# Graph layer on one core: other load order, predicated rank copies, and a new split of the sorting columns

## The chip, the cores and the metric

The kernel runs on one core of a Trainium2 chip. The metric is the device time of one execution in microseconds (us). TensorE (PE) multiplies matrices, VectorE (DVE) and ScalarE (ACT) compute elementwise, GpSimd (POOL) computes elementwise and issues indirect transfers, and SyncE (SP) issues the loads and stores. The engines run their own instruction streams and meet at semaphores. Below, all times without a unit are microseconds.

## The reference

The input is a table x of 3125 nodes with 256 values and 50,000 edges (src, dst). The layer normalises the rows and adds two branches to x; then comes a mixture of experts with 16 experts, two for each node. Cut to what matters:

```python
xn = _layernorm(x, axis=-1)
def mlp(h): return jax.nn.relu(h @ w1 + b1) @ w2 + b2
agg = jax.ops.segment_sum(mlp(xn[col]), row, num_segments=N)   # row, col = src, dst
gnn = mlp(xn + agg)
qkv = (xn @ Wqkv.T + bqkv)                                     # 8 heads of 32
...
kv_mod = jnp.einsum('bhni,bhnj,bhne->bhije', kn, kn, vN)       # second-order terms
...
x = x + gnn + mix
x = x + ffn(_layernorm(x))
```

A message depends on its source row alone, so the kernel computes 3125 messages, not 50,000, stores them to memory, and later gathers them by edge. For that it needs the edges sorted by the tile of the target node: 416 columns of 128 slots, one bucket to a column.

## The kernel before, in words

Node n stands in partition n // 25, tile n % 25: 25 tiles (T) of 125 rows (P). Each engine's order is written out by hand; loops are unrolled or hardware loops.

**Start.** SyncE loads x in five blocks of five tiles (each cut into rows 0 to 111 and 112 to 124), one after the other: each block waits for the one before. Behind block 0 it issues src, dst, w1 and w2, and behind block 1 Wqkv, Wproj and seven small loads (`SMALL`, lines 502 to 505), five of them broadcasts to 125 rows. VectorE takes moments of tiles 0 to 4, ScalarE a root (line 746), VectorE normalises five tiles, waits for all small loads and splits the biases into three half-precision parts (`split_bias`, lines 1061 to 1070); then come the moments of the other 20 tiles, `encode` of the edges, and 25 counts of edges by bucket (line 1101). Behind the third group of five counts it waits for the second root and normalises tiles 5 to 9.

**Front.** For each of 25 tiles TensorE computes the hidden rows (line 1652), transposes the next tile (line 1628), projects to queries, keys and values with the bias (lines 1668, 1670), and makes the message (line 1678). ScalarE copies each result out of PSUM, normalises a row five tiles ahead (line 774), and squares the queries and keys of the tile before (line 759); GpSimd halves these squares four times and once more (`halve`, lines 634, 636) to get norms. There is one buffer of squares, so the squares of tile t wait for the halving of tile t - 1. GpSimd waits for all small loads ahead of its first halving.

**Sorting.** TensorE waits behind tile 4 for all counts. VectorE then gives each edge its place: in five waves of five buckets it marks the edges of a bucket (line 1133), scans for running numbers (line 1136), multiplies by the marks (line 1139) and adds to `pos` (line 1141), and turns `pos` into column and slot (lines 1142 to 1146). This is the key (`sort_key_ok`).

**Columns.** The sorted list is a product over 400 groups of 125 edges (`EC`), here called columns: VectorE makes a value row of 128 slots (`hot_d`, line 1155) and a slot row of 416 (`hot_q`, line 1156), and TensorE multiplies them into one bank (line 1638). Eight pairs of rows form a ring. `EARLY` = 112 columns are made in the last seven front tiles, 16 a tile; the rest in the key tiles, `PER` = 12 a tile. In the key tiles ScalarE makes every third value row in two steps, a squared distance (line 859) and a clipped ramp (line 850).

**Key tiles.** For 25 tiles GpSimd normalises the keys (lines 672, 673) and makes six of eight head products of 125 x 512 (line 678); ScalarE copies two heads to PSUM (line 828) and VectorE makes their products (line 1182). TensorE multiplies keys with values (lines 1726 to 1731) and the head products in two groups of four (line 1710); the columns stand between them. The last key tile has no columns: VectorE decodes the sorted list there. Then GpSimd gathers 416 columns of messages (line 693) while the queries are worked off; then come the second pass, the routing, 64 expert tiles and the last normalisation.

## Time and profile before

Runs: 1502.54 median of three, 1501.8 to 1506.15. Profiled execution: 1503.13, its span 1501.4.

| engine | busy us | share | instructions |
|---|---|---|---|
| TensorE (PE) | 1137.4 | 76% | 6668 |
| VectorE (DVE) | 941.4 | 63% | 2221 |
| ScalarE (ACT) | 466.4 | 31% | 1230 |
| GpSimd (POOL) | 915.9 | 61% | 993 |

The page also cuts the span into 40 slices of 37.5 us. VectorE stands at nine tenths or more from the second slice to the eleventh, that is until about 412 us, and at about half behind that. The shares of the whole span mix stages with different limits; a stage is read from busy time in its own stretch, and the price of an operation from the starts of neighbours in the timeline. An instruction's own duration can overlap with the next one's start.

### The profile page before, as it was taken

The page shows a single profiled execution, that of the slowest core. Times are in us where ns is not written, and L with a number is a line of the kernel's source. Part 1 is how long each engine was busy: PE and PEld are TensorE (multiplying, and loading weights), DVE is VectorE, ACT ScalarE, POOL GpSimd, SP SyncE. Part 2 cuts the span into 40 slices and gives each one's busy share as a digit, 9 for nine tenths or more (in the row PEclk, how much of TensorE's full clock was granted, in tenths as well). Part 3 has the DMA queues.
Part 4 walks back from the last instruction along what each step waited for, and adds up shares of the span by engine and source line. Part 5 has one row for each costly group of instructions (what it writes and reads, how often), then busy time and mean ns, then how long its engine had stood idle before and what let it go on. Part 6 is the DMA issues. An engine that isn't in the chain of part 4 may idle for free.

```text
span 1501.4 us, 24492 instructions
## 1 busy us (share of the span) xinstructions
PE 1137.4 (76%) x6668; PEld 791.4 (53%) x6669; DVE 941.4 (63%) x2221; ACT 466.4 (31%) x1230; POOL 915.9 (61%) x993
## 2 busy tenths in 40 slices
PE   3998869888856778777778777777892699999900
PEld 2665534333343545544445454455782599999800
DVE  4999989999964555555555555554357433433366
ACT  1454225555502223222222222322341133333312
POOL 4375249999976776776666666674002367855416
PEclk9999979999977988899988899989995799999955
DMA  6000000000023232333222333335661222222292
GB/s 159 22 25 21 14 9 1 0 0 0 0 74 88 85 94 86 90 88 90 88 87 89 90 115 119 112 91 57 186 211 55 99 70 71 70 70 70 63 246 95
DMA packets 50464, 116.25 MB, mean 77 GB/s; under 512 B 11117, under 2 KB 24909, under 8 KB 50288
## 3 DMA queue, kind: packets, MB, share of 16 engines
q0 software_dynamic: 26832, 74.54, 17.6%
q1 hardware_dynamic: 23584, 41.14, 9.3%
q8 instruction: 22, 0.36, 0.1%
q14 instruction: 26, 0.21, 0.0%
HBM read 97.65 MB, written 17.99 MB: 77 GB/s over the span
## 4 chain that ended last, share of the span: by engine, by line
PE 42%; issue 15%; DVE 13%; POOL 11%; another core or an unknown queue 8%; DMA 3%; DVEq 3%; ACT 2%; SPq 1%; POOLq 1%; ACTq 0%
PE bank L1764 11%; PE bank L2015 8%; PE bank L2026 7%; POOL big L678 5%; POOL big L634 4%; DVE node_buf L1229 3%; PE bank L1929 2%; DVEq L1229 2%; PE bank L1824 2%; DMA x_buf<-x 1%; PE bank L1816 1%; PE bank L1710 1%; DMA big<-xn_rows 1%; PE bank L1793 1%
## 5 line engine op out<-in xcount | busy, mean ns | idle before, releaser
L693 POOL DMA_INDIRECT big<-msg_rows,const x416 | 428.1, 1029 | 185.8 <-issue 101.3
L1229 DVE TENSOR_TENSOR node_buf<-node_buf,bank 125x256 f32 x416 | 174.6, 420 | 274.1 <-PE bank L1764 113.6
L1764 PE MATMUL bank<-big 128*128 128x256 f32 x832 | 254.2, 433 | 76.2 <-DVE node_buf L1229 53.5
L1764 PEld LDWEIGHTS bank<-big 128*128 128x128 f32 x832 | 159.5, 210 | 130.7 <-DVE node_buf L1229 66.5
L914 ACT ACTIVATE big<-bank 128x500 f32<-128x500 f32 (+1 forms) x208 | 110.6, 570 | 277.0 <-remote 206.3
L1156 DVE TENSOR_SCALAR big<-bank,big 125x416 bf16<-125x416 f16 x400 | 185.4, 482 | 0.0
L678 POOL TENSOR_TENSOR big<-big 125x512 f32<-125x512 f32 x150 | 170.5, 1174 | 4.9 <-POOL big L673 3.4
L1008 ACT ACTIVATE mid<-bank,const 128x128 f32<-128x128 f32 x256 | 73.3, 368 | 206.7 <-PE bank L2015 201.4
L1638 PE MATMUL bank<-big 125*128 125x416 bf16 x400 | 106.9, 351 | 31.8 <-DVE big L1156 21.5
L634 POOL TENSOR_TENSOR big<-big 125x256 f32<-125x256 f32 (+1 forms) x100 | 65.0, 650 | 107.9 <-ACT big L759 102.0
L2026 PE MATMUL bank<-big,mid 128*128 x512 | 121.0, 380 | 0.0
L727 POOL DMA_INDIRECT moe_rows<-mid,const x64 | 71.9, 1123 | 76.8 <-DVE mid L1545 73.6
L1155 DVE TENSOR_SCALAR big<-bank,big 125x128 f16<-125x128 f16 x304 | 101.4, 333 | 0.0
L2026 PEld LDWEIGHTS bank<-big,mid 128*128 128x128 f32 x512 | 92.3, 190 | 10.1 <-issue 0.2
L1638 PEld LDWEIGHTS bank<-big 125*128 125x128 f16 x400 | 37.1, 98 | 108.2 <-DVE big L1156 68.8
L1545 DVE TENSOR_TENSOR mid<-bank,node_buf 128x256 f32<-128x256 f32 x64 | 27.2, 425 | 92.0 <-PE bank L2026 80.6
L1816 PE MATMUL bank<-big,const 96*128 96x250 bf16 (+1 forms) x416 | 65.7, 283 | 24.0 <-ACT big L914 12.1
L718 POOL DMA_INDIRECT mid<-xn_rows,const x64 | 63.1, 987 | 27.2 <-issue 13.4
L1668 PE MATMUL bank<-mid,big 128*125 128x384 f32 x200 | 79.1, 521 | 0.0
L1824 PE MATMUL bank<-big 128*32 128x250 f32 (+1 forms) x832 | 71.3, 401 | 0.7 <-issue 0.4
L2015 PEld LDWEIGHTS bank<-mid 128*128 128x128 f32 x512 | 63.4, 195 | 1.6
L2015 PE MATMUL bank<-mid 128*128 128x128 f32 x512 | 63.5, 278 | 0.0
(302 smaller groups left out, 1973.5 us busy)
## 6 DMA issues: line engine op xcount, KB each, us to landing
big<-L_ffn_w SPq DMA_DIRECT2D x32, 512.0 KB
big<-msg_rows,const POOLq DMA_INDIRECT x416
big<-moe_rows SPq DMA_DIRECT2D x10, 560.0 KB
msg_rows<-big SPq DMA_DIRECT2D x25, 125.0 KB
xn_rows<-mid POOLq DMA_DIRECT2D x5, 625.0 KB, 6.0
x_buf<-x SPq DMA_DIRECT2D x5, 560.0 KB
big<-xn_rows SPq DMA_DIRECT2D x5, 560.0 KB
out<-big SPq DMA_DIRECT2D x5, 560.0 KB
```

The source lines that it names most:

```text
L634: chain.add(pool.tensor_tensor(part[:, :, 0:w], part[:, :, 0:w], part[:, :, w:2 * w], ALU.add))
L678: pool.tensor_tensor(pairs[:, h, :].rearrange("p (d i) -> p d i", i=DH), k[:, h, 0:DH].unsqueeze(1).broadcast_to([P, 16, DH]), windows(k[: ...
L693: pool.indirect_dma_start(msgs[n % (2 * GB)], None, msg_rows, bass.IndirectOffsetOnAxis(edge_idx[:, n:n + 1], 0)).then_inc(msgs_in[n % (2 ...
L914: act.activation(q_pairs[:, c % 2, 2 * b:2 * b + 2, 0:P * tiles], bview(2 + b, 2, P * tiles), ACT.Square).then_inc(s.q_pairs_ok, 1)
L1155: dve.tensor_scalar(hot_d, iota_ps[0:P, 0:128], col(slot_r), col(val_dst), ALU.is_equal, ALU.mult)
L1156: dve.tensor_scalar(hot_q, iota_ps[0:P, :], col(slot_q), col(pow_loc), ALU.is_equal, ALU.mult).then_inc(s.col_hot_ok, 1)
L1229: dve.tensor_tensor(rows, rows, agg_ps[2 * half + j][0:P, :], ALU.add).then_inc(s.agg_add, 1)
L1638: mm(sort_ps, hot_d, hot_q, skip_group_check=True, **group).then_inc(s.col_mm, 1)
L1764: mm(agg_ps[k % 4], hot_src[:, turn, k, :], msgs[slot], start=True, stop=True, skip_group_check=True).then_inc(s.agg_mm, 1)
L1824: last = mm(bank[g][32 * h:32 * h + 32, 0:P * tiles], kv[:, g, c, 32 * h:32 * h + 32], q_pairs[:, c % 2, h, 0:P * tiles], start=False, sto ...
L2015: last = mm(bview(2 + j % 2, 4, 128)[:, f, :], w1_turn[j % 2][:, FF * k + 128 * f:FF * k + 128 * f + 128], tokT[:, j % 2, k, :], start=k = ...
L2026: last = mm(bank[6 + j % 2][:, 0:D], hidT[:, j % 2, c, :], w[:, D * c:D * c + D], start=c == 0, stop=c == 3)
```

## The change

The diff, cut to its core:

```diff
-EARLY = 112
-PER = 12
+EARLY = 160
+PER = 10
+RING = 10
+FRONT_ACT = (2, 5, 8, 11, 14)
+KEY_ACT = (1, 3, 5, 7, 9)
...
-        col_hot = [(... ) for _ in range(8)]
+        col_hot = [(... ) for _ in range(RING)]
+        ranks = bank[1][0:P, 0:EC]
-        kd_ps = [bank[5 + i][0:P, 0:96]...(h=2) ...]
+        kd_ps = [bank[5 + i][0:P, 0:144]...(h=3) ...]
...
-        SMALL = [(bqkv_bc, bqkv.partition_broadcast(P)), (b2_bc, gnn_b2.partition_broadcast(P)),
-                 (bsum_bc, gnn_b2.partition_broadcast(P)), (bproj_bc, bproj.partition_broadcast(P)),
-                 (temp_t, temperature...partition_broadcast(P)),
+        three = lambda view: view[0:65:32]
+        EXTRA = [(bsum_bc, gnn_b2.partition_broadcast(P)), (bproj_bc, bproj.partition_broadcast(P)),
+                 (temp_t, temperature...partition_broadcast(P))]
+        SMALL = [(three(bqkv_bc), bqkv.partition_broadcast(3)), (three(b2_bc), gnn_b2.partition_broadcast(3)),
                  *[(gnn_b1T[:, k:k + 1], ...) for k in range(2)]]
             load_x(0)                                                          # SyncE
+            sp.dma_start(raw_w[:, 0:6, :], Wqkv...).then_inc(s.raw_in, 16)
+            sp.wait_ge(s.bias_zero, 1)
+            for view, dram in SMALL:
+                sp.dma_start(view, dram).then_inc(s.bias_in, 16)
+            sp.dma_start(w1_sb, ...).then_inc(s.gnn_in, 16)
+            sp.dma_start(raw_w[:, 6:8, :], Wproj...).then_inc(s.proj_in, 16)
+            sp.dma_start(w2_sb, ...).then_inc(s.gnn_in, 16)
             sp.dma_start(src_i, ...)
             sp.dma_start(dst_i, ...)
-            sp.dma_start(w1_sb, ...)
-            sp.dma_start(w2_sb, ...)
             for g in range(1, T // G):
                 sp.wait_ge(s.x_in, 32 * g)
                 load_x(g)
-                if g == 1:
-                    ...
+            for view, dram in EXTRA:
+                sp.dma_start(view, dram).then_inc(s.extra_in, 16)
-            pool.wait_ge(s.bias_in, 16 * len(SMALL))
+            pool.wait_ge(s.extra_in, 16 * len(EXTRA))
-                for h in range(6):                                             # GpSimd, key tile
+                for h in range(5):
+            def column_gap(n, buffer, i):                                      # ScalarE
+                if not at(i, range(RING)):
+                    act.wait_ge(s.col_mm, i - (RING - 1))
+                if not at(n, (0, 1)):
+                    act.wait_ge(s.col_val_ok, n - 1)
+                act.activation(col_gap[buffer], iota_r[0:P, :], ACT.Square,
+                               bias=neg_slot_r[:, bass.ds(i, 1)]).then_inc(s.col_gap_ok, 1)
+            def column_value(n, buffer, i, slot):
+                act.wait_ge(s.col_gap_ok, n + 1)
+                act.activation(col_hot[slot][1], col_gap[buffer], ACT.Relu, scale=neg_val[...],
+                               bias=val_dst[...]).then_inc(s.col_val_ok, 1)
+            def early(t, *picks):
+                first = T - EARLY // 16
+                todo = [(t + (k == 5) - first, k % 5) for k in picks if first <= t + (k == 5) < T]
+                todo = [(tile * 5 + k, tile * 16 + FRONT_ACT[k]) for tile, k in todo]
+                if todo and todo[0][0] == 0:
+                    act.wait_ge(s.sort_key_ok, 1)
+                for n, i in todo:
+                    column_gap(n, n % 2, i)
+                for n, i in todo:
+                    column_value(n, n % 2, i, i % RING)
             def front(g, rows_follow):
                 ...
+                    early(t, 1, 2)
                 ...
+                    early(t, 3)
                 ...
+                    early(t, 4)
                 ...
+                    early(t, 5)
                     if not at(t, (0,)):
                         squares(t - 1)
-                    if at(t, (2,)):
+                    if at(t, (3,)):
                         root(G, T, 2)
-            with act.Fori(1, T // G - 1) as g:
-                front(g, True)
-            front(T // G - 1, False)
+            for g in range(1, T // G):
+                front(g, g < T // G - 1)
-            def value_columns(t, turn):                    # four a key tile
+            def value_columns(t):                          # KEY_ACT, five a key tile
...
+            dve.memset(bias_bc[0:96, :], 0.0).then_inc(s.bias_zero, 1)         # VectorE
             moments(0, G)
             inverse(0, G, 1)
-            normalise(0)
+            normalise(0, 2)
             split_bias()
-            moments(G, T)
+            normalise(2, G)
             dve.wait_ge(s.edges_in, 32)
             ...
             encode()
+            moments(G, T)
-                if w == 2:
+                if w == 0:
                     inverse(G, T, 2)
                     ...
-                    normalise(1)
+                    normalise(G, 2 * G)
-            dve.wait_ge(s.preps, 1)
                 for j in range(G):
-                    last = dve.tensor_tensor_scan(wave_pos[:, j, :], ones..., wave_hot[:, j, :], off[...], ALU.mult, ALU.add)
-                step(last)
-                step(dve.tensor_tensor(wave_pos, wave_pos, wave_hot, ALU.mult))
-                for j in range(G):
-                    step(dve.tensor_tensor(pos, pos, wave_pos[:, j, :], ALU.add))
+                    step(dve.tensor_tensor_scan(ranks, ones..., wave_hot[:, j, :], off[...], ALU.mult, ALU.add))
+                    step(dve.copy_predicated(pos, wave_hot[:, j, :].bitcast(I16), ranks))
-                    if not (share and c % 3 == 2):         # columns: who makes the value row
+                    if (place + c) % per not in on_act:
-                for j in range(2):                         # VectorE, key tile
+                for j, (lo, hi) in enumerate(((0, 4), (4, 7), (7, 10))):
-                        columns(..., PER // 2, True)
+                        columns(t * PER + EARLY + lo, lo, hi - lo, PER, KEY_ACT)
                     pair_product(t, turn, j)
+                    lo, hi = ((0, 3), (3, 5), (5, 8), (8, 10))[n]              # TensorE, key tile
+                        columns(t * PER + EARLY + lo, lo, hi - lo, ...)
```

The bias rows are now loaded into partitions 0, 32 and 64 of rows that VectorE has cleared; the broadcasts to 125 rows that only GpSimd and the norms need come last (`EXTRA`). Scans write to PSUM (`ranks`, in the bank that the columns use later), and a predicated copy puts the marked numbers into `pos`; every scan and copy waits for the operation in front. The front has 160 columns in ten tiles (15 to 24), the key tiles ten each. The ring holds ten pairs of rows, and ScalarE makes the value rows of columns 2, 5, 8, 11 and 14 of a front tile and of 1, 3, 5, 7 and 9 of a key tile. TensorE's transpose in tile 0 moves ahead of its wait for the split biases. In a key tile GpSimd makes five head products, VectorE three.

## Rows read from the trace of the kernel before

**Rows 1.** Busy time by engine (PE, PEld, DVE, ACT, POOL) in a stretch of key tiles.

```profile
260.00:300.00 40.00, 34.54 (x204) 15.21 (x200) 40.00 (x111) 21.12 (x63) 39.18 (x42) 1.00 0.00 0
```

**Rows 2.** Timeline of VectorE (start, duration): first column, ninth of tile 24, first key.

```profile
132.95 0.34 DVE L1155 TENSOR_SCALAR big<-bank,big 125x128 f16<-125x128 f16 x1
...
204.04 0.33 DVE L1155 TENSOR_SCALAR big<-bank,big 125x128 f16<-125x128 f16 x1
...
218.82 0.32 DVE L1155 TENSOR_SCALAR big<-bank,big 125x128 f16<-125x128 f16 x1
```

**Rows 3.** Timeline of VectorE: first sorting wave, second's start, end of the waves.

```profile
66.52 0.96 DVE L1133 TENSOR_SCALAR big<-big 125x400 f16<-125x400 f16 x5
67.52 5.26 DVE L1136 TENSOR_TENSOR_SCAN big<-const,big 125x400 f32<-125x400 f32 x5
72.81 2.35 DVE L1139 TENSOR_TENSOR big<-big 125x2000 f32<-125x2000 f32 x1
75.19 3.47 DVE L1141 TENSOR_TENSOR big<-big 125x400 f32<-125x400 f32 x5
78.70 1.34 DVE L1133 TENSOR_SCALAR big<-big 125x400 f16<-125x400 f16 x5
...
130.18 0.37 DVE L1142 TENSOR_SCALAR big<-big 125x400 f32<-125x400 f32 x1
```

**Rows 4.** Timeline of VectorE in half a key tile.

```profile
250.39 0.66 DVE L1182 TENSOR_TENSOR big<-big,bank 125x512 f32<-125x512 f32 x1
250.98 0.33 DVE L1155 TENSOR_SCALAR big<-bank,big 125x128 f16<-125x128 f16 x1
251.24 0.47 DVE L1156 TENSOR_SCALAR big<-bank,big 125x416 bf16<-125x416 f16 x1
251.64 0.32 DVE L1155 TENSOR_SCALAR big<-bank,big 125x128 f16<-125x128 f16 x1
...
254.41 0.67 DVE L1182 TENSOR_TENSOR big<-big,bank 125x512 f32<-125x512 f32 x1
```

**Rows 5.** Timeline of GpSimd in the key tiles: head products of two tiles.

```profile
235.39 6.80 POOL L678 TENSOR_TENSOR big<-big 125x512 f32<-125x512 f32 x6 [0.16 <-POOL big L673]
...
243.30 6.82 POOL L678 TENSOR_TENSOR big<-big 125x512 f32<-125x512 f32 x6 [0.16 <-POOL big L673]
```

**Rows 6.** ScalarE's groups in key tiles: busy, mean ns, idle before, releasers.

```profile
L850 ACT ACTIVATE big<-big 125x128 f16<-125x128 f16 x96 | 43.7, 479 | 0.0
L859 ACT ACTIVATE big<-const,big 125x128 f16<-125x128 f16 x96 | 35.7, 395 | 58.9 <-PE bank L1638 54.7 <-ACT big L850 4.1
```

**Rows 7.** Timeline of VectorE: bias split, second inverse, counts behind it and the last.

```profile
26.30 0.69 DVE L1065 CAST big<-mid 96x1024 bf16<-96x1024 f32 x1 [12.08 <-DMA const<-L_gnn_b]
...
55.89 0.28 DVE L1050 RECIPROCAL const<-const 125x20 f32<-125x20 f32 x1
...
57.92 0.56 DVE L1101 TENSOR_SCALAR_CACHE_REDUCE big<-big 125x400 f16<-125x400 f16 x1
...
62.94 0.08 DVE L1101 DVE_READ_ACCUMULATOR big<-big 125x1 f32 x1
```

**Rows 8.** Busy time in two stretches of the start (last: clock, DMA share, GB/s).

```profile
12.00:14.00 2.00, 0.00 (x0) 0.00 (x0) 2.00 (x3) 0.00 (x1) 1.71 (x3) 1.00 1.09 246
...
19.00:20.00 1.00, 1.00 (x7) 1.00 (x6) 0.00 (x0) 0.81 (x4) 0.00 (x0) 1.00 0.32 124
```

**Rows 9.** Chain of waits: one block of x, start and us.

```profile
28.44 4.64 DMA x_buf<-x
```

**Rows 10.** Timeline of GpSimd: the add behind the small loads, the first halving.

```profile
26.35 1.22 POOL L626 TENSOR_TENSOR mid<-mid,big 125x256 f32<-125x256 f32 x1 [9.04 <-DMA const<-L_gnn_b]
...
44.27 2.57 POOL L634 TENSOR_TENSOR big<-big 125x256 f32<-125x256 f32 x4 [15.52 <-ACT big L759]
```

**Rows 11.** Timeline of TensorE: hidden rows of tiles 5 and 15.

```profile
64.30 1.16 PE L1652 MATMUL bank<-big,mid 128*128 128x125 f32 x8
...
117.00 1.05 PE L1652 MATMUL bank<-big,mid 128*128 128x125 f32 x8
```

More of the change, by code:

```diff
@@ L95, in __init__ @@
         self.raw_in = sem("raw_in")
+        self.proj_in = sem("proj_in")
+        self.extra_in = sem("extra_in")
+        self.bias_zero = sem("bias_zero")
         self.bias_in = sem("bias_in")
@@ L379, in program @@
         b.at = sorting
-        col_hot = [(b.take([NQ], BF16, parts=P), b.take([128], F16, parts=P)) for _ in range(8)]
+        col_hot = [(b.take([NQ], BF16, parts=P), b.take([128], F16, parts=P)) for _ in range(RING)]
         col_gap = [b.take([128], F16, parts=P) for _ in range(2)]
@@ L387, in program @@
         slot_pair = big[:, sorting + NQ * 5:sorting + NQ * 6]
-        assert b.at + D <= after
-        b.at = sort_end = after
+        b.at = sort_end = max(after, b.at)
         norm = b.take([T, 2 * H], parts=P)
@@ L520, in _ @@
                 load_x(g)
-                if g == 1:
-                    sp.dma_start(raw_w[:, 0:6, :], Wqkv.rearrange("(k p) c -> p k c", p=128)).then_inc(s.raw_in, 16)
-                    sp.dma_start(raw_w[:, 6:8, :], Wproj.rearrange("(k p) c -> p k c", p=128)).then_inc(s.raw_in, 16)
-                    for view, dram in SMALL:
-                        sp.dma_start(view, dram).then_inc(s.bias_in, 16)
+            for view, dram in EXTRA:
+                sp.dma_start(view, dram).then_inc(s.extra_in, 16)
             with sp.Fori(0, T // G) as g:
@@ L1135, in _ @@
                 for j in range(G):
-                    last = dve.tensor_tensor_scan(wave_pos[:, j, :], ones[0:P, 0:1].broadcast_to([P, EC]), wave_hot[:, j, :],
-                                                  off[:, w * G + j:w * G + j + 1], ALU.mult, ALU.add)
-                step(last)
-                step(dve.tensor_tensor(wave_pos, wave_pos, wave_hot, ALU.mult))
-                for j in range(G):
-                    step(dve.tensor_tensor(pos, pos, wave_pos[:, j, :], ALU.add))
+                    step(dve.tensor_tensor_scan(ranks, ones[0:P, 0:1].broadcast_to([P, EC]), wave_hot[:, j, :],
+                                                off[:, w * G + j:w * G + j + 1], ALU.mult, ALU.add))
+                    step(dve.copy_predicated(pos, wave_hot[:, j, :].bitcast(I16), ranks))
             step(dve.tensor_scalar(slot_q, pos, -half, 1.0 / SLOT, ALU.add, ALU.mult))
@@ L1146, in _, with columns @@
             dve.tensor_scalar(neg_slot_r, slot_r, -1.0, None, ALU.mult).then_inc(s.sort_key_ok, 1)
-            def columns(first, ring, count, share=False):
+            def columns(first, place, count, per, on_act):
                 for c in range(count):
-                    hot_q, hot_d = col_hot[(ring + c) % 8]
+                    hot_q, hot_d = col_hot[(place + c) % RING]
                     col = lambda a: a[:, bass.ds(first + c, 1)]
-                    if not (isinstance(first, int) and first + c < 8):
-                        dve.wait_ge(s.col_mm, first + c - 7)
-                    if not (share and c % 3 == 2):
+                    if not (isinstance(first, int) and first + c < RING):
+                        dve.wait_ge(s.col_mm, first + c - (RING - 1))
+                    if (place + c) % per not in on_act:
                         dve.tensor_scalar(hot_d, iota_ps[0:P, 0:128], col(slot_r), col(val_dst), ALU.is_equal, ALU.mult)
@@ L1629, in transpose_rows, with columns @@
                 last.then_inc(s.xnT_mm, 1)
-            def columns(first, ring, count, shared={}):
+            def columns(first, place, count, values):
                 for c in range(count):
-                    hot_q, hot_d = col_hot[(ring + c) % 8]
+                    hot_q, hot_d = col_hot[(place + c) % RING]
                     pe.wait_ge(s.col_hot_ok, first + c + 1)
-                    if c in shared:
-                        pe.wait_ge(s.col_val_ok, shared[c])
+                    if c in values:
+                        pe.wait_ge(s.col_val_ok, values[c])
                     group = dict(start=at(first, (0,)) and c == 0, stop=at(first, (EC - count,)) and c == count - 1)
@@ L1641, in early @@
                 if t >= T - EARLY // 16:
-                    columns((t - T) * 16 + EARLY + 4 * step, 4 * step, 4)
+                    first = (t - T) * 16 + EARLY + 4 * step
+                    columns(first, first, 4, {c - 4 * step: first // 16 * 5 + n + 1 for n, c in enumerate(FRONT_ACT)})
             def front(g):
@@ L1705, in heads @@
             def heads(t, turn, g):
-                pe.wait_ge(s.pairs_ok, t * 6 + (6 if g else 4))
+                pe.wait_ge(s.pairs_ok, t * 5 + (5 if g else 4))
                 if g:
-                    pe.wait_ge(s.pairs_too_ok, t * 2 + 2)
+                    pe.wait_ge(s.pairs_too_ok, t * 3 + 3)
                 for h in range(4):
@@ L1719, in some_columns @@
                 def some_columns(n):
+                    lo, hi = ((0, 3), (3, 5), (5, 8), (8, 10))[n]
                     if not last_one:
-                        columns(t * PER + EARLY + 3 * n, EARLY + PER * turn + 3 * n, 3, {2: t * 4 + n + 1})
+                        columns(t * PER + EARLY + lo, lo, hi - lo, {c - lo: 50 + t * 5 + k + 1 for k, c in enumerate(KEY_ACT)})
                 pe.wait_ge(s.k_row_ok, t + 1)
```

64 lines of the change are left out of this document (29 added, 35 removed).

## The prediction

> **What bounds the kernel now.** I read the busy shares in slices first: VectorE is nearly full from the second slice to the eleventh, until about 412 us, and everything that the change touches lies before 420 us. Behind that come the gathers, the mix, the second pass and the experts; they start from the sorted list and from the last key tile, so a shift there is carried to the end whole. The chain of waits names GpSimd and "issue" for this part, so I checked it against busy time by stretch: in 40 us of key tiles VectorE is busy 40.00, GpSimd 39.18, TensorE 34.54, ScalarE 21.12 [rows 1]. VectorE has no gap at all; GpSimd is a close second. The timelines then give the prices of single operations. Three VectorE stages stand one behind the other: the start and the counts (to 66.5), five sorting waves (to 130.2), then columns, first in the last seven front tiles (from 132.95), then in 24 key tiles (from 218.82) [rows 2, 3].
>
> **Key tiles.** A half tile runs from one head product to the next in 4.02 (250.39 to 254.41), so a tile takes 8.04 [rows 4]. From starts in the same rows: a value row 0.26, a slot row 0.40, a head product 0.59. Check: 8 x 0.26 + 12 x 0.40 + 2 x 0.59 = 8.06. After: ten columns, five of their value rows on ScalarE, three head products: 5 x 0.26 + 10 x 0.40 + 3 x 0.59 = 7.07. That is 0.99 less in 24 tiles, 23.8; from the measured 8.04 it is 0.97, 23.3, which I take. Tile 24 has no columns and one product more, +0.6. Sum **-22.7**.
> Does VectorE stay the bound? GpSimd's tile is 243.30 - 235.39 = 7.91, its six products 6.80 of it, 1.13 each [rows 5]; with five it is 6.78, under 7.07, and it may run ahead. ScalarE pays 0.40 + 0.48 a column [rows 6], 4.4 for five, and about 1.3 for its copies: 5.7. TensorE loses two columns and is under 6.9 (34.54 / 40 x 8.04). The new wait on VectorE's own path is that each tile's first head product needs TensorE's second head group of the tile before, which needs VectorE's third product. That group takes about 1.1 and 0.2 to start; four columns, 2.1, lie in between and hide it. If that cover went, it would cost up to 1.3 a tile. The ring of ten holds a whole tile, so a slot is free once the same column of the tile before is through TensorE; ScalarE's 54.7 of waiting on columns [rows 6] should mostly go, which is worth nothing by itself.
>
> **Columns in the front.** From the first column to the ninth of tile 24 VectorE takes 204.04 - 132.95 = 71.1 for 104 columns and the norms, and from there to the first key column 14.8 (TensorE's last projection, squares, halvings, roots) [rows 2]. The last is a chain through four engines that the change leaves as it is. 104 x 0.655 = 68.1, so the norms and rest are 3.0. After: 152 columns; of 16, eleven with both rows and five with the slot row only, (11 x 0.26 + 16 x 0.40) / 16 = 0.579, so 88.0. The stage grows by 88.0 - 68.1 = **+19.9** for 48 columns more.
> ScalarE's five columns a tile, 4.4, join about 3.5 of its own front work: 7.9 of 9.3, so it fits as a sum. As a loop it is tighter: the value rows wait for the tile's hidden rows on ScalarE, TensorE's columns wait for them, the projection behind those columns, and ScalarE's next copies for that. With busy times of the trace I get 8.7 to 9.2 a tile, against 9.26 on VectorE. I take it as hidden, barely.
>
> **Sorting waves.** Before, a wave multiplies (72.81 to 75.19, 2.4) and adds five times (3.5) [rows 3]: 5.9. After, five predicated copies, each behind its own scan. No row shows a predicated copy. Ends: 0.19, a one-input 400-wide operation of half words (0.96 for five), and 1.05, a scan (5.26 for five) [rows 3]; below nothing it can't be, since it is an instruction more. The nearest row is the add, also 400 wide with two tensors and a wait: 0.70. I take 0.70. Each scan now is waited for; an unwaited operation starts 0.07 before the one in front ends [rows 4], and with the semaphore I take 0.10 for that. 5 x 0.70 + 5 x 0.10 = 4.0, 1.9 less a wave, 9.4 in five: 63.7 (66.52 to 130.18) becomes 54.3.
> The Trainium skill (VectorE: DVE Perf Modes, "The DRAIN you can't avoid") says that a semaphore behind each operation costs nothing extra; rows 4 speak against it. By that rule the sum would be 2.5 lower.
> The Trainium skill (SBUF — State Buffer, "Who interferes with whom") says that a VectorE instruction with one SBUF input outside the two-port modes leaves GpSimd alone. A copy that reads its ranks from PSUM would then not be stretched as the adds are; at 0.60 instead of 0.70 the sum would again be 2.5 lower. No run here shows it.
>
> **The start.** Now VectorE waits 12.1 for the last small load and splits the biases at 26.30 [rows 7]. Those broadcasts are cut from 125 rows to three and moved ahead, so that wait goes; what is late next? Loads at full rate move 246 GB/s; loads of 125 rows alone keep 0.32 of the engines and 124 GB/s [rows 8]. Ahead of the second x block stand 2.21 MB (x, Wqkv, w1, Wproj, w2): 9.0, from 2 to 11; src and dst, 0.40 MB in 125 rows, 3.2: 14.2; the block itself 2.6: 16.8; three more at 4.6 [rows 9]: 30.6. SyncE's new wait for the memset costs nothing: VectorE clears the rows first of all, 1.1 at most, while SyncE still issues x and Wqkv; were it late, all these loads would be. VectorE: split done near 18, encode near 26, statistics near 34, first counts near 37.
> Then the new wait. Three broadcasts of 125 rows are issued behind the last x block (after 26), 0.25 MB at 124 GB/s, in by 33. GpSimd waits for them before its first halving; they are its only gate, and squares, halvings and the second root queue behind. Its add, 1.2 [rows 10], and its scale, 1.1, end at 35.4; halving of tile 0, 2.9 (2.6 [rows 10] and the last step): 38.3; ScalarE's squares of tile 1, 0.6; halving 2.9: 42; squares of tile 2 and the root, now in tile 3, 0.9: 43. VectorE stands from 37 to 43 for that root. Inverse and five rows 2.0, twenty counts at 5.0 for ten, 3.6 to the first wave [rows 3, 7]: 58.7 instead of 66.5, 7.8 earlier. Without the stand it would be about 53; with the broadcasts late by 5, 64.
> The keys are ready at 58.7 + 54.3 + 2.8 = 115.8 instead of 132.95: **-17.1**. TensorE gets to tile 15 at 117.00 - 64.30 = 52.7 [rows 11] after its fifth tile, which starts 2.2 ahead of the waves: 109.2. So it waits 6.6 for the keys, and ScalarE with it; VectorE decides.
>
> **Sum.** -22.7 + 19.9 - 17.1 = -19.9. The profiled execution took 1503.13 (span 1501.4 and 1.7 around it), 0.6 over the median of the runs, 1502.54; 1503.1 - 19.9 = **1483**.
>
> **Rivals.**
> 1. The predicated copy costs what a scan does, 1.05 and a wait of 0.10, so 25 x 0.45 = 11 more: 1494. For it: the scan is the other operation here that is not one result a cycle. Against: a copy carries nothing from element to element.
> 2. VectorE is no longer the bound of a key tile: TensorE's order (two head groups, ten columns, each behind its own wait) or the head round trip sets some 7.5 to 7.6 a tile. 24 x 0.5 = 12 more: 1495. For it: TensorE is busy 6.9 of 8.04 now. Against: it mostly waits for columns there.
> 3. The front's loop through ScalarE becomes the bound; this one can end slower. Place: value rows in front tiles 15 to 24. Price: a wait as ScalarE has now in the key tiles, 54.7 / 24 = 2.3 a tile [rows 6], once or twice in the loop of 8.9. Once, 11.2 instead of 9.26, +19: 1502, no change. Twice, 13.5, +42: 1525. It decides from 9.26, and the kernel is slower than before from 11.3 a tile. Against: the ring of ten lets VectorE run ahead through the projection.
> 4. The broadcasts land early or GpSimd's chain is short, so that VectorE hardly stands at the root: 5 to 8 less, 1476.
> That the change does not do what it says I exclude: each count of operations is written out in it.
>
> **Numbers.** Forecast 0.58, rival 1 0.13, rival 2 0.12, rival 3 0.12 (0.05 no change, 0.07 slower), rival 4 0.05. A measurement of this kernel tells 0.3%, 4.5 us, from no change. Faster 0.58 + 0.13 + 0.12 + 0.05 = 0.88, same 0.05, slower 0.07. Unknown costs: the copy from 0.19 to 1.05 gives -13 to +11, the start 5 either way, a key tile up to +12. Range 1470 to 1498; rival 3 is mostly left out. The likeliest case alone: 1475 to 1491.
>
> **What would show it.** Head products 7.07 a tile apart on average and VectorE busy 40 of 40 in a key stretch; else rival 2, and the releaser of VectorE's idle time names it. First column near 116; predicated copies 0.6 to 0.8. Front tiles 15 to 24 at 9.3; VectorE idle there on columns is rival 3. VectorE idle some 6 before the second inverse, released by ScalarE's root. First key column near 222 (218.8 + 19.9 - 17.1), the sorted list done near 399. The prediction is wrong if the stretch behind the sorted list changes its own length, or if the first column comes after 125.

## The result and the profile after

The changed kernel takes 1480.4 (median of eight, 1479.04 to 1482.39), the kernel before 1505.25 beside it (median of eight, 1501.8 to 1507.37): the ratio is 0.9839, 95% interval 0.9827 to 0.9852. 1483 was forecast, with a range of 1470 to 1498. The profiled execution took 1481.75 with a span of 1480.1; the one before 1503.13, so these two differ by 21.4, and the sums below are made against that. The medians of eight differ by 24.9, where 19.9 was forecast.

| VectorE, us from the span's start | before | forecast | after |
|---|---|---|---|
| sorting waves start | 66.52 | 58.7 | 58.67 |
| waves done | 130.18 | 113.0 | 108.41 |
| first column | 132.95 | 115.8 | 110.51 |
| first key column | 218.82 | 221.6 | 217.58 |
| gathers start, behind the sorted list | 420.00 | 400.1 | 396.66 |
| gathers to the end of the execution | 1083.1 | 1083.1 | 1085.1 |

The three terms of the forecast, read from this: key tiles and the list behind them -22.1 (201.2 became 179.1; -22.7 forecast), columns in the front +21.2 (85.9 became 107.1; +19.9), keys ready -22.4 (-17.1). These make -23.3. The stretch behind is 2.0 longer, which makes -21.4.

The timeline of VectorE in the changed kernel (start and duration in us), from the mark of the first wave to the mark of the second, answers to [rows 3]:

```profile
58.67 0.96 DVE L1158 TENSOR_SCALAR big<-big 125x400 f16<-125x400 f16 x5
59.67 1.06 DVE L1161 TENSOR_TENSOR_SCAN bank<-const,big 125x400 f32<-125x400 f32 x1
60.76 0.60 DVE L1163 COPY_PREDICATED big<-big,bank 125x400 f32<-125x400 int16 x1
61.40 1.06 DVE L1161 TENSOR_TENSOR_SCAN bank<-const,big 125x400 f32<-125x400 f32 x1
...
68.34 1.06 DVE L1158 TENSOR_SCALAR big<-big 125x400 f16<-125x400 f16 x5
...
108.41 0.37 DVE L1164 TENSOR_SCALAR big<-big 125x400 f32<-125x400 f32 x1
```

A scan takes 1.09 to the start of its copy, the copy 0.64 to the next scan: 1.73 for the pair. A first wave is 9.67 long (12.18 in [rows 3]), and five of them 49.7 (63.7).

The same view in a key tile, from one tile's first head product (L1204) to the next tile's, with the three products of a tile, answers to [rows 4]:

```profile
249.66 0.69 DVE L1204 TENSOR_TENSOR big<-big,bank 125x512 f32<-125x512 f32 x1
...
251.97 0.69 DVE L1204 TENSOR_TENSOR big<-big,bank 125x512 f32<-125x512 f32 x1
...
254.03 0.69 DVE L1204 TENSOR_TENSOR big<-big,bank 125x512 f32<-125x512 f32 x1
...
256.74 0.69 DVE L1204 TENSOR_TENSOR big<-big,bank 125x512 f32<-125x512 f32 x1
```

A tile takes 7.08. GpSimd's timeline beside it, two tiles, in brackets the idle time ahead of the instruction and what ended it, answers to [rows 5]:

```profile
302.24 5.68 POOL L688 TENSOR_TENSOR big<-big 125x512 f32<-125x512 f32 x5 [0.47 <-PE bank L1734]
...
309.31 5.68 POOL L688 TENSOR_TENSOR big<-big 125x512 f32<-125x512 f32 x5 [0.45 <-PE bank L1734]
```

Five products take 5.68 and the tile 7.07: GpSimd now waits 0.46 a tile for a group of heads, which waits for VectorE. Busy time by engine in 226 to 386 (TensorE, its weight loads, VectorE, ScalarE, GpSimd) answers to [rows 1], the busy shares of TensorE and GpSimd times 7.08 being 6.4 and 6.7 a tile:

```profile
226.00:386.00 160.00, 145.72 (x874) 65.48 (x870) 158.41 (x404) 112.47 (x317) 151.45 (x160) 1.00 0.00 0
```

From 217.6 to 389 VectorE has one wait, in the second tile (view of waits by line: us in total, times, longest):

```profile
DVE big L1204 <- PE bank L1734: 1.6, 1, 1.6
```

24 x 7.08 and this 1.6 are the 171.5 from the first key column to the decoding of the list.

### The profile page after: what moved, and what is told of

Same layout as the page of the kernel before. It is cut to its first block, busy times and chain, and to the rows that moved or that the text cites. A ratio compares the mean times of both kernels' runs of the same rounds, so it can differ in the third digit from the quotient of the medians.

```text
span 1480.1 us, 24559 instructions
## 1 busy us (share of the span) xinstructions
PE 1138.5 (77%) x6668; PEld 795.8 (54%) x6669; DVE 921.9 (62%) x2168; ACT 523.2 (35%) x1378; POOL 875.0 (59%) x968
## 4 chain that ended last, share of the span: by engine, by line
PE 46%; issue 16%; DVE 12%; POOL 10%; another core or an unknown queue 6%; DMA 3%; DVEq 3%; ACT 2%; SPq 1%; POOLq 1%; ACTq 0%
PE bank L1789 13%; PE bank L2040 8%; PE bank L2051 7%; POOL big L688 4%; POOL big L644 4%; DVE node_buf L1251 3%; PE bank L1849 2%; PE bank L1841 2%; PE bank L1954 2%; DVEq L1251 2%; DMA big<-xn_rows 1%; PE bank L1734 1%; PE bank L1823 1%; DMA x_buf<-x 1%
## 5 line engine op out<-in xcount | busy, mean ns | idle before, releaser
L1789 PE MATMUL bank<-big 128*128 128x256 f32 x832 | 260.7, 442 | 58.6 <-DVE node_buf L1251 38.0
L1789 PEld LDWEIGHTS bank<-big 128*128 128x128 f32 x832 | 164.4, 217 | 114.4 <-DVE node_buf L1251 56.5
L688 POOL TENSOR_TENSOR big<-big 125x512 f32<-125x512 f32 x125 | 142.2, 1174 | 10.9 <-PE bank L1734 9.8
L644 POOL TENSOR_TENSOR big<-big 125x256 f32<-125x256 f32 (+1 forms) x100 | 55.5, 555 | 113.9 <-ACT big L769 108.0
L1841 PE MATMUL bank<-big,const 96*128 96x250 bf16 (+1 forms) x416 | 69.7, 296 | 20.2 <-issue 12.1
L1567 DVE TENSOR_TENSOR mid<-bank,node_buf 128x256 f32<-128x256 f32 x64 | 27.2, 425 | 91.4 <-PE bank L2051 78.7
L786 ACT ACTIVATE big<-big 125x128 f16<-125x128 f16 x170 | 78.7, 482 | 1.0
L1177 DVE TENSOR_SCALAR big<-bank,big 125x128 f16<-125x128 f16 x230 | 78.7, 342 | 0.0
L921 ACT ACTIVATE big<-bank 96x1000 bf16<-96x1000 bf16 (+1 forms) x26 | 25.2, 968 | 132.8 <-remote 101.9
```

The costliest lines, as they stand in the source:

```text
L644: chain.add(pool.tensor_tensor(part[:, :, 0:w], part[:, :, 0:w], part[:, :, w:2 * w], ALU.add))
L688: pool.tensor_tensor(pairs[:, h, :].rearrange("p (d i) -> p d i", i=DH), k[:, h, 0:DH].unsqueeze(1).broadcast_to([P, 16, DH]), windows(k[: ...
L1789: mm(agg_ps[k % 4], hot_src[:, turn, k, :], msgs[slot], start=True, stop=True, skip_group_check=True).then_inc(s.agg_mm, 1)
L1841: last = mm(bview(2 + b, 2, w)[:, h % 2, :], sel[0:96, c, :], qT[:, g, w * h:w * h + w], start=True, stop=True, skip_group_check=True)
```

## The experiments

Kernels of one group ran beside the kernel before on one chip: e1 to e4 beside 1511.05, e5 to e8 beside 1504.49, e9 to e11 beside 1504.06. Times of different groups are compared by their ratio to it, and by the profiles up to the gathers.

| | ratio (95%) | waves start | first column | gathers start | behind |
|---|---|---|---|---|---|
| after | 0.9839 (0.9827 to 0.9852) | 58.7 | 110.5 | 396.7 | 1083.4 |
| e1 old waves | 0.9941 (0.992 to 0.9962) | 59.0 | 123.6 | 408.5 | 1093.5 |
| e2 ranks in SBUF | 0.9884 (0.9856 to 0.9912) | 58.3 | 114.1 | 400.7 | 1090.8 |
| e3 six and two products | 0.9982 (0.9968 to 0.9997) | 58.6 | 110.7 | 417.1 | 1090.2 |
| e4 bias add later | 0.9846 (0.9824 to 0.9869) | 57.7 | 111.0 | 397.6 | 1091.1 |
| e5 e4 and root sooner | 0.9806 (0.9776 to 0.9836) | 54.1 | 106.0 | 391.6 | 1084.1 |
| e6 six values a key tile | 0.9804 (0.9768 to 0.9839) | 59.6 | 111.3 | 392.4 | 1079.7 |
| e7 seven values a front tile | 0.9844 (0.9817 to 0.9871) | 59.2 | 112.7 | 397.7 | 1081.9 |
| e8 columns in the gap | 0.9839 (0.9803 to 0.9874) | 58.9 | 112.0 | 398.5 | 1077.5 |
| e9 after again | 0.9823 (0.979 to 0.9856) | 58.6 | 110.7 | 396.5 | 1085.8 |
| e10 e5 and e6 | 0.9759 (0.9735 to 0.9784) | 53.4 | 105.4 | 386.2 | 1081.1 |
| e11 e5 and TensorE late | 0.9815 (0.9785 to 0.9844) | 53.4 | 107.1 | 392.5 | 1082.5 |

The last column is the span less the start of the gathers. The code there is the same in every row, and it comes out at 1077.5 to 1093.5; before it was 1081.4.

### e1: the old sorting waves

```diff
-step(dve.tensor_tensor_scan(ranks, ..., wave_hot[:, j, :], ...))
-step(dve.copy_predicated(pos, wave_hot[:, j, :].bitcast(I16), ranks))
+last = dve.tensor_tensor_scan(wave_pos[:, j, :], ..., wave_hot[:, j, :], ...)
...
+step(last)
+step(dve.tensor_tensor(wave_pos, wave_pos, wave_hot, ALU.mult))
+step(dve.tensor_tensor(pos, pos, wave_pos[:, j, :], ALU.add))      # five times
```

> The changed kernel with the sorting waves of before (scans into SBUF, one multiplication of 2000, five adds). Theory (VectorE alone decides when the keys are ready): the five waves take 63.7 us as before instead of 49.7, the first column comes at 124.5 instead of 110.5, nothing gives it back: 1480.4 + 14.0 = 1494. Rival (the front is bound by TensorE and ScalarE, which at 110.7 reach tile 15 no earlier than the keys; VectorE's delay is partly made good behind it): the first key column moves by 6 at most, 1486.

The five waves took 62.5, the first column came 13.1 later and the gathers 11.8 later; the ratio rose by 0.0102, 15 us, of which the stretch behind holds some part. The theory holds: what VectorE saves in the waves goes to the end, nearly whole; 1.3 was given back. The rival's 6 is excluded.

### e2: ranks in SBUF

```diff
-step(dve.tensor_tensor_scan(ranks, ...
-step(dve.copy_predicated(pos, wave_hot[:, j, :].bitcast(I16), ranks))
+step(dve.tensor_tensor_scan(wave_pos[:, j, :], ...
+step(dve.copy_predicated(pos, wave_hot[:, j, :].bitcast(I16), wave_pos[:, j, :]))
```

> The changed kernel with the scans' ranks written to and copied from SBUF instead of PSUM; all else the same. Theory (the copy costs 0.607 in every one of its 25 executions because its ranks come from PSUM; from SBUF it is stretched beside GpSimd's halvings as the adds of before were, 0.69 in the mean, up to 1.0): copies 0.68 to 0.72, the halvings longer (0.65 in the mean instead of 0.555), waves 52 to 53.5 instead of 49.7, 1483 to 1484. Rival (the copy costs what it does wherever the ranks lie): copies 0.60 to 0.62, waves 49.7, 1480.4. By the Trainium skill (SBUF — State Buffer, Who interferes with whom) two SBUF inputs would contend with GpSimd, one would not; that is the theory's side.

One line of each kernel, the copies alone (durations in ns: shortest/median/longest; first and last start in us). After:

```profile
L1163 DVE COPY_PREDICATED big<-big,bank x25: 602/608/612, 60.8 to 107.8; 125x400 f32<-125x400 int16 x25
```

With ranks in SBUF:

```profile
L1164 DVE COPY_PREDICATED big<-big x25: 606/618/1016, 60.4 to 111.4; 125x400 f32<-125x400 int16 x25
```

The groups of VectorE during the waves show the means. After:

```profile
L1161 DVE TENSOR_TENSOR_SCAN bank<-const,big 125x400 f32<-125x400 f32 x25 | 27.4, 1096 | 0.9
L1163 DVE COPY_PREDICATED big<-big,bank 125x400 f32<-125x400 int16 x25 | 15.2, 607 | 0.9
L1158 DVE TENSOR_SCALAR big<-big 125x400 f16<-125x400 f16 x25 | 5.2, 273 | 0.2
```

With ranks in SBUF:

```profile
L1162 DVE TENSOR_TENSOR_SCAN big<-const,big 125x400 f32<-125x400 f32 x25 | 28.2, 1128 | 0.9
L1164 DVE COPY_PREDICATED big<-big 125x400 f32<-125x400 int16 x25 | 17.3, 691 | 0.9
L1159 DVE TENSOR_SCALAR big<-big 125x400 f16<-125x400 f16 x25 | 6.3, 318 | 0.2
```

Alone, the copy costs 0.61 from either memory. With the ranks in SBUF, beside GpSimd's halvings, four copies are stretched to 0.72 and four to 1.0. With the ranks in PSUM none is: in the ten kernels of this document that have them there, 250 copies take 600 to 621 ns. So the place of the ranks is worth 25 x 0.084 = 2.1 for the copies, and that is shown. The waves as a whole are 4.0 longer and the gathers come 4.0 later; of this, 0.8 for the scans and 1.1 for the marks are not shown to belong to the edit, as five waves take 49.6 to 51.5 among the ten kernels whose waves are the same. The theory's 0.68 to 0.72 for a copy holds, and the rival's 0.60 to 0.62 is excluded. The Trainium skill (SBUF — State Buffer, Who interferes with whom) has it that only a VectorE instruction which needs the port shared with GpSimd contends with it; the two lines of copies agree, 612 ns at the longest against 1016. GpSimd's mean halving in the waves hardly changed, 716 ns after and 738 here, so that this half of the expectation missed.

### e3: six and two head products

```diff
-for h in range(5):                     # GpSimd
+for h in range(6):
...
-for j, (lo, hi) in enumerate(((0, 4), (4, 7), (7, 10))):   # VectorE: one product behind each
+for j, (lo, hi) in enumerate(((0, 5), (5, 10))):
```

> The changed kernel with the head products of a key tile split as before: GpSimd six, VectorE two. Theory (VectorE is the bound at 7.07 to 7.15 a tile only because GpSimd has five products; with six GpSimd's tile of 7.9 is the longest): key tiles 7.9 us, 24 x 0.76 = 18 more, 1498.5; VectorE shows gaps released by TensorE's heads. Rival (VectorE alone decides, GpSimd may fall behind or has slack): 0.59 less a tile, 24 x 0.59 = 14 less, 1466.

The gathers came 20.4 later. GpSimd's timeline has two tiles 7.90 apart:

```profile
305.09 6.79 POOL L688 TENSOR_TENSOR big<-big 125x512 f32<-125x512 f32 x6 [0.17 <-POOL big L683]
...
312.99 6.79 POOL L688 TENSOR_TENSOR big<-big 125x512 f32<-125x512 f32 x6 [0.16 <-POOL big L683]
```

VectorE's head products in 226 to 408 (busy us, mean ns, then idle us ahead of them and its releasers):

```profile
L1204 DVE TENSOR_TENSOR big<-big,bank 125x512 f32<-125x512 f32 x46 | 31.4, 682 | 28.7 <-ACT bank L865 26.2 <-PE bank L1734 2.5
```

VectorE has less to do and stands 28.7. The theory's 7.9 a tile holds, but not the releaser that it named: VectorE waits for ScalarE's copy of two heads, which waits for GpSimd's keys, and hardly for TensorE. From the first key column to the gathers it took 199.6, against 201.2 in the kernel before, so taking two columns out of a key tile was worth little until a product moved from GpSimd to VectorE with it.

### e4 and e5: what VectorE stands for at the second root

e4:

```diff
-pool.wait_ge(s.extra_in, 16 * len(EXTRA))     # with the add and the scale behind it
 ...
 front(0)                                      # halvings
+pool.wait_ge(s.extra_in, 16 * len(EXTRA))     # with the add and the scale behind it
```

> The changed kernel with GpSimd's wait for the three broadcasts of 125 rows, and the add and scale behind it, moved behind the halvings of the first five tiles but one group (0 to 2). Theory (VectorE's stand of 4.6 at the second root is set by this wait, through halvings and squares): ScalarE reaches the root about 38, VectorE stands under 1 us, the waves start near 54.7, TensorE's front moves with them, 1480.4 - 4 = 1476.5. Rival (TensorE's tiles of 5.0 from tile 5 to tile 15 decide when columns start, as it reached tile 15 at 110.7 and the keys were ready at 110.5): the waves start earlier but the first column does not pay it back, 1480.

e5, beside that:

```diff
-if at(t, (3,)):
+if at(t, (2,)):
     root(G, T, 2)
```

> e4 with ScalarE's second root put at the end of its tile 2 instead of tile 3, nothing else. e4 had left a stand of 3.77 us where 0 to 1 was expected: the root came at 40.94, right behind ScalarE's third squares, at the pace of TensorE's tiles of 5.0. Theory (the root's place in ScalarE's order sets it, once GpSimd's wait is gone): ScalarE is at the end of tile 2 at 36.0, VectorE's statistics are done at 35.2, so the root ends before the first five counts do (37.6): stand 0 to 0.3, waves from 54.0, first column near 106.5 (110.5 before it), sorted list 4 to 4.6 earlier than in the changed kernel, 391.5, ratio 0.981. Rival (TensorE's tiles from 5 to 15 decide when the columns start): waves from 54, first column near 106.5 too, but VectorE then waits for TensorE in tile 15 and the first key column moves by under 1.5 us, ratio 0.983 to 0.984.

The second inverse (L1075) on VectorE, after:

```profile
42.31 0.28 DVE L1075 RECIPROCAL const<-const 125x20 f32<-125x20 f32 x1 [4.59 <-ACT const L756]
```

in e4:

```profile
41.35 0.28 DVE L1075 RECIPROCAL const<-const 125x20 f32<-125x20 f32 x1 [3.77 <-ACT const L756]
```

and in e5, where nothing is waited for:

```profile
38.04 0.28 DVE L1075 RECIPROCAL const<-const 125x20 f32<-125x20 f32 x1
```

In e4 the theory missed. Its rival came close in time, but not for its reason: the waves hardly started earlier. The wait for the broadcasts is worth 0.8 of the 4.6, and why is seen in ScalarE's timeline of e4:

```profile
35.42 0.62 ACT L769 ACTIVATE big<-big 125x512 f32<-125x512 f32 x1
...
39.16 0.87 ACT L819 ACTIVATE big<-bank 125x384 f32<-125x384 f32 x2 [2.24 <-PE bank L1693]
40.14 0.38 ACT L826 ACTIVATE big<-bank 125x256 f32<-125x256 f32 x1
40.42 0.62 ACT L769 ACTIVATE big<-big 125x512 f32<-125x512 f32 x1
40.94 0.30 ACT L756 ACTIVATE const<-const 125x20 f32<-125x20 f32 x1
```

The root stands behind ScalarE's copies of tile 3, and these come at TensorE's pace of 5.0 a tile (35.42 to 40.42 from squares to squares). A tile sooner, in e5, the stand is gone. The first key column came 4.9 earlier, so its rival (under 1.5) is excluded, and the gathers came 5.1 earlier, a little more than expected. The ratio is 0.0033 lower, though the two intervals overlap. With the root in tile 3, two gates lay within a microsecond of each other (41.91 and 40.94 for the root's start), and only the later one shows in a profile.

The root a tile sooner without e4's edit was not run. ScalarE's timeline of the changed kernel allows an estimate:

```profile
38.16 0.63 ACT L769 ACTIVATE big<-big 125x512 f32<-125x512 f32 x1 [3.74 <-POOL big L646]
```

This row is the squares of tile 1, which the root follows by 0.5 in e5. Put there, it would start at about 38.7 instead of 41.91, and some 3.2 of the 4.6 would go by this edit alone, where e4's alone took 0.8.

### e6: six value rows of a key tile on ScalarE

```diff
-KEY_ACT = (1, 3, 5, 7, 9)
+KEY_ACT = (1, 3, 4, 6, 7, 9)
 ...
```

> The changed kernel with six of a key tile's ten value rows on ScalarE instead of five, so VectorE makes four. Theory (VectorE is the bound of a key tile, the others have 0.3 or more to spare): 0.255 less a tile, 24 tiles in 6.1 less, sorted list at 389.6 instead of 395.7, ratio 0.980. Rival (GpSimd's tile, 6.7 to 6.8, or TensorE's, 6.5 busy, is as long as VectorE's new 6.85): tiles of 7.0, 3 less or nothing, VectorE shows idle time released by TensorE's heads or ScalarE's copies; ratio 0.982 to 0.984.

A tile went from 7.08 to 6.82, as calculated (299.49 to 306.31 in VectorE's timeline):

```profile
299.49 0.68 DVE L1204 TENSOR_TENSOR big<-big,bank 125x512 f32<-125x512 f32 x1
...
306.31 0.67 DVE L1204 TENSOR_TENSOR big<-big,bank 125x512 f32<-125x512 f32 x1
```

The gathers came 4.2 earlier, though the first key column had come 0.8 later: 5.0 of the 6.1. VectorE stays the bound from tile to tile; the rival of a second engine at 7.0 is excluded. GpSimd's own sum, 6.6 to 6.7 a tile, is now the next.

### e7: seven value rows of a front tile on ScalarE

```diff
-FRONT_ACT = (2, 5, 8, 11, 14)
+FRONT_ACT = (1, 3, 5, 7, 10, 12, 14)
 ...
```

> The changed kernel with seven of a front tile's sixteen value rows on ScalarE instead of five. This is rival 3 of the prediction put to the test. If ScalarE's loop in the front has room (it waits 23.7 of the 83 us of these tiles, all for TensorE's projection): a tile is 0.51 shorter on VectorE, 8.7 instead of 9.21, 10 tiles give 5.1 less, first key column at 212.5, ratio 0.980. If it is hidden barely, as the prediction has it (8.7 to 9.2 a tile in the loop, and two value rows more are 1.76 more in it): tiles of 9.5 to 10.9, VectorE idle on ScalarE's and TensorE's columns, 3 to 17 us more, ratio 0.986 to 0.995.

From the first column to the last norms it took 104.8, against 105.7 after: 0.9 was gained, not the 5.1 of a loop with room, nor were 3 to 17 lost. (That the first column came 2.2 later here lies within the spread of this stage: in kernels with the same waves, from their start to the first column, it is 51.7 to 53.8.) VectorE's timeline shows why, the first column of two tiles:

```profile
150.06 0.34 DVE L1177 TENSOR_SCALAR big<-bank,big 125x128 f16<-125x128 f16 x1 [0.79 <-PE bank L1660]
...
159.69 0.34 DVE L1177 TENSOR_SCALAR big<-bank,big 125x128 f16<-125x128 f16 x1 [0.79 <-PE bank L1660]
```

A tile takes 9.63 (9.21 after), with VectorE waiting for a free place in the ring. The loop through ScalarE and TensorE is real and was the bound here from the fourth tile on; the first three still ran at VectorE's pace, 8.70 each. With five rows it is hidden: in 140 to 190 VectorE is busy 50.00 of 50 after, 45.62 in e7.

### e8: columns in the gap behind the front

```diff
 columns(EARLY - 16, EARLY - 16, 16, 16, FRONT_ACT)
+columns(EARLY, 0, 4, PER, KEY_ACT)
 ...
 dve.wait_ge(s.sort_rows_ok, 4)
+columns(EARLY + 4, 4, 6, PER, KEY_ACT)
 norms(T - G, T, 2)
 ...
-if not at(t, (T - 1,)):                # key tiles
+if not at(t, (0, T - 1)):
```

> The changed kernel with the ten columns of key tile 0 put where VectorE stands behind the front (3.4 us for TensorE's last columns, 3.7 us for ScalarE's last roots): four ahead of the counting of filled buckets, six ahead of the last norms. Theory (VectorE has the only work of this stretch that sets the end; the chain of squares, halvings and roots beside it keeps its length): the last norms stay at 216.3, key tile 1's first column comes 4 to 5 earlier, sorted list at 391 to 392 instead of 395.7, ratio 0.981. Rival (GpSimd's features and head products of tile 0 start only when they did, and VectorE's first products wait for TensorE's heads): the gain is taken back in the first tiles, under 1.5 us left, ratio 0.983.

The gathers came 1.8 later than after, 1.5 of which the first column was late already. The gain was taken back at once (VectorE's timeline):

```profile
224.76 0.34 DVE L1177 TENSOR_SCALAR big<-bank,big 125x128 f16<-125x128 f16 x1 [3.21 <-PE bank L1662]
...
230.28 0.69 DVE L1206 TENSOR_TENSOR big<-big,bank 125x512 f32<-125x512 f32 x1 [3.31 <-PE bank L1736]
```

GpSimd's first head products start behind the last halving, at 219.30 here and at 217.59 after; TensorE holds its columns behind them, and the ring is full. The rival was right: idle time of the bounding engine is worth filling only if what it waits for next comes earlier too.

### e9, e10 and e11

e9 is the changed kernel again; e10 has the edits of e5 and e6; e11 is e5 with

```diff
-for f in range(2):
+for f in (0, 1, 0, 1) if at(g, (1,)) else range(2):     # hidden rows of tiles 5 to 9 twice
```

> The changed kernel itself, unaltered, beside the next two: it shows how far the stretches come out alike in two executions. All theories: first column 110.5, first key column 217.6, gathers from 396.7, each within 1; ratio to the kernel before 0.984. The stretch behind the sorted list was 1081.4 us before and 1083.4 after in the first two profiles; if these 2 us belong to the change, it is again 1083 to 1084 on this chip; if it is the spread of that stretch (it was 1077.5 to 1084.1 in e5 to e8, whose code behind the list is the same), it is anything from 1077 to 1094.

> e5 and e6 together: GpSimd's wait for the broadcasts behind its first halvings, the second root at the end of ScalarE's tile 2, and six of ten value rows of a key tile on ScalarE. Theory (both save time of the one engine that sets the end up to the sorted list, in stages one behind the other, so they add): gathers start at 396.7 - 5.1 - 4.9 = 386.7, ratio 0.9839 - 10/1505 = 0.977. Rival (GpSimd, at 6.7 a tile against VectorE's 6.82, starts its products no earlier than before and holds the tiles): half of e6's gain stays, gathers at 389, ratio 0.979.

> e5 with TensorE made late: in tiles 5 to 9 it computes the hidden rows twice (four matmuls more a tile, about 1.0 us, 5.0 in all), so that it reaches tile 15 at 110.9 while the keys are ready at 106.0 as in e5. Theory (VectorE decides; TensorE may be late at tile 15 by the ring's ten columns, 5.8 us, and catches up, since it waits 20 of the 83 us of these tiles for columns): VectorE stops for 0 to 1 in tile 15, first key column and gathers within 1.5 of e5's (213 and 391.6), ratio 0.981. Rival (the pace of TensorE sets the start of the columns; the cut in the sorting waves was worth only what TensorE's earlier arrival allowed): everything from the first key column on 4 to 5 later, ratio 0.984.

In e9 every stage up to the gathers came within 0.2 of the first profile of after, and the stretch behind was 1085.8. Over all runs that stretch varies by 16, so the 2.0 is not shown to belong to the change.

e10 takes 1468.47, 11.8 less than e9 beside it, and the gathers start 10.3 earlier: the two gains add, and it is faster than both kernels. Its key tiles are full on VectorE and nearly so on GpSimd (busy time by engine in 226 to 376: TensorE, its weight loads, VectorE, ScalarE, GpSimd):

```profile
226.00:376.00 150.00, 141.04 (x846) 62.59 (x838) 150.00 (x375) 126.99 (x352) 146.28 (x156) 1.00 0.00 0
```

e11 came out as its theory has it, but as a weaker test than planned. A tile of 6 to 9 took 5.89 instead of 5.00 (58.12 to 64.01 from message to message). Tile 5, behind TensorE's wait for the counts, took 7.76, no longer than the 7.78 in e5; the granted clock in it was 0.76 here and 0.64 there. So 3.6 were added and not 5.0. The hidden rows of tile 15 end at 108.7, 1.6 after the first column instead of the 5 intended. From the first column to the gathers it took 285.4, in e5 285.6. So TensorE may be 1.6 late there at no cost; how much more is open.

## Why the prediction came out as it did

**Key tiles: right, to 0.01 a tile.** 7.07 was forecast and 7.08 is measured. The one-tile start-up of 1.6 was left out. Rival 2 (7.5 to 7.6 a tile) did not happen, and e6 shows that even at 6.82 nothing else binds. e3 shows the condition: GpSimd at six products would have cost 20.

**Columns in the front: right, 1.3 too small.** A tile of 16 takes 9.21 (9.26 forecast). From the first column to the ninth of tile 24 it is 91.4 (91.0). From there to the first key column it is 15.7, where the 14.8 of [rows 2] was carried over. That the ring of ten lets VectorE run two columns further ahead of TensorE's last tile, 1.2, fits; no run tested it.

**Keys ready: the right mechanism, 5.3 too small.** The start came at 58.67 against 58.7, though not by the steps as sized: the counts ran about when forecast (35.2 to 37.7), the stand ended at 42.3 instead of 43 and was 4.6 instead of 6, and from its end to the first wave it took 16.4 instead of 15.7. That these cancel is luck. No run put the old load order back, so the earlier start is read from the two traces alone. Of the 5.3, 0.7 lie behind the waves (2.1 to the first column, where 2.8 was carried over), and 4.6 in the waves, which took 49.7 instead of 54.3:
- the copy starts the next scan after 0.64, not 0.70: 25 x 0.06 = 1.5;
- a scan followed by its copy costs 1.09, not 1.15: 1.5;
- the waves of before were 63.7 - 5 x 12.18 = 2.8 longer than five first waves, and the forecast kept all of it. After, it is 49.7 - 5 x 9.67 = 1.4. Why it fell is open: it is 1.3 to 3.1 in the ten kernels with these waves.

These make 4.4 of 4.6. The two prices were too high because the first wave of [rows 3], from which both were read, was itself stretched. In the last wave of e1 scans and adds run undisturbed:

```profile
111.31 4.82 DVE L1162 TENSOR_TENSOR_SCAN big<-const,big 125x400 f32<-125x400 f32 x5
...
118.44 3.02 DVE L1167 TENSOR_TENSOR big<-big 125x400 f32<-125x400 f32 x5
```

Five adds take 3.02 here and 3.47 in [rows 3], five scans 4.82 and 5.26. From start to start an undisturbed add is 0.61, and an undisturbed scan with no wait behind it 0.95, as four such steps and a last scan of 1.03 make 4.82. With its wait a scan costs 1.09: the wait adds 0.14, more than the 0.10 of the forecast. The rule of the Trainium skill (VectorE: DVE Perf Modes, The DRAIN you can't avoid), by which a semaphore costs nothing extra, does not fit these scans. This last wave of e1 takes 11.3 in all (110.23 to 121.49), so the waves of before held about 63.7 - 5 x 11.3 = 7 of stretch. Of the 14.0 that the new waves save, some 8 are cheaper operations and some 6 less stretch. That the stretch comes from GpSimd's halvings is argued: in e1 they end at 111.4, just as the undisturbed scans begin, and e2 shows it for the copies by the place of their operand. No run took the halvings away.

Rival 1, a copy as dear as a scan, is excluded by 612 ns at the longest, and e1 shows that the saving went to the end.

**TensorE at tile 15: near in time by luck, wrong in slack.** 109.2 was forecast, and the hidden rows of that tile start at 109.73. Two misses cancel in this: tile 5 took 8.1 instead of the 5.1 of before (see the last section), and the nine tiles behind it 45.0 instead of 47.6. And since the waves were faster than forecast, it waits 0.5 for the first column, not 6.6 (TensorE's timeline):

```profile
109.73 1.05 PE L1675 MATMUL bank<-big,mid 128*128 128x125 f32 x8
111.31 0.35 PE L1660 MATMUL bank<-big 125*128 125x416 bf16 x1 [0.52 <-DVE big L1178]
```

**The step that failed is the price of the stand at the second root.** The chain was followed in the right order: GpSimd's scale ended at 35.6 (35.4 forecast), its halving of tile 0 at 38.0 (38.3), the root at 42.2 (43). The first of these is near by luck: GpSimd's add started at 34.5, when the last broadcast was in (33 forecast), and add and scale took 1.1 instead of 2.3. But what is late next was not asked. "Without the stand it would be about 53", and rival 4's 5 to 8 for early broadcasts, took this chain for the only one. Taking its gate away gave 0.9 at the waves' start (e4), since TensorE's pace with the root in tile 3 was a second gate close behind; with the root a tile sooner too, the waves start at 54.1 (e5), still 1 behind the 53. The forecast time didn't suffer, because the gate was there.

**Rival 3 (the loop through ScalarE)** did not happen with five rows, as forecast; e7 shows that its place and kind were right, and that it binds with seven, at 9.63 a tile. "Hidden, barely" was a fair reading.

**The end.** The three terms make -23.3 where -19.9 was forecast: 5.3 more from the keys, 0.6 less from the key tiles and 1.3 less from the front. The stretch behind gave back 2.0 in the profiled execution, and the profiles of the same code differ by more than that. So the total is nearer to the forecast than its largest term, because misses of opposite sign cancel.

## What to carry to other kernels

Price an added operation by the nearest row, and look at whether that row was itself stretched by a neighbour: an add and a copy differ by 0.03 when undisturbed, and a copy stretched beside GpSimd costs up to 0.4 more. Before you sell a wait, ask what is second: two gates within a microsecond look like one in the profile, and removing the later gives only the difference. Work moved off the bounding engine can pay until the next engine's own sum is reached, so write down every engine's sum per tile (here 7.1 on VectorE, 6.7 on GpSimd, 6.4 on TensorE) and stop there; filling the bounding engine's gaps pays only when its next supplier is earlier too.

## What the runs showed of the hardware

A predicated copy of 125 x 400 to 32-bit values cost 602 to 612 ns with its data in PSUM, a little more than a two-input add at its shortest (575 in the kernel before).

TensorE's granted clock had fallen after its stand. Behind its wait of 8.0 for the counts, tile 5 took 8.1 (56.66 to 64.76 from hidden rows to hidden rows) where the next took 5.0, at a granted clock of 0.60, the last figure but two in this view of busy time:

```profile
55.50:64.70 9.20, 9.19 (x31) 6.82 (x32) 7.52 (x22) 2.10 (x6) 0.00 (x0) 0.60 0.00 0
64.70:109.70 45.00, 45.00 (x227) 32.80 (x226) 43.17 (x69) 28.30 (x73) 28.45 (x45) 1.00 0.09 27
```

Between levels of 1.2 and 2.4 GHz, 0.60 means that most of that tile ran at the lower. Before, TensorE waited 1.1 there and its tile 5 took 5.1. That these 3.1 cost nothing here, as VectorE's keys came no sooner, is argued from the times above; no run took them away.
